# A graph network on one core: index copies at the head of ScalarE's slot, gathers released by the turned rows, paired address loads, loops of two turns

## The edit

The index copy goes to the head of ScalarE's slot and waits for the gathers that read the same index buffer two slots earlier (`s_x_rows`), not for the turned rows. The wait for the turned rows goes to GpSimd, ahead of the first gather of a slot. GpSimd's first gather goes ahead of `part3`, the second stays behind it. Both addresses of a count pair are read in one load, on SyncE and on ScalarE. The two-pair loops of ScalarE and VectorE have two turns in a body.

```diff
@@ SyncE; the same on ScalarE
-            def put(n, k, t):
-                w = sp.value_load(goal[0:1, bass.ds(n, 1)], min_val=0, max_val=NWA + DUMMY - 1)
+            def windows_of(m):
+                return nc.values_load_multi_w_load_instructions(goal[0:1, bass.ds(2 * m, 2)], engines=[mybir.EngineType.SP],
+                                                                min_val=0, max_val=NWA + DUMMY - 1)[1]
+
+            def put(w, k, t):
                 sp.dma_start(adj[:, bass.ds(w, 1), :].rearrange("p o c -> p (o c)"), cnt_bf_rows[:, k, t, :]).then_inc(s_adj_st[k], 16)
...
             def puts(m, k):
                 sp.wait_ge(s_narrowed, m + 3)
                 sp.sem_inc(s_pad, 1)
+                w = windows_of(m)
                 for t in range(2):
-                    put(2 * m + t, k, t)
+                    put(w[t], k, t)
@@ GpSimd
                 if js[0] == 0:
                     pool.wait_ge(s_idx_x, g + 1)
                     pool.sem_inc(s_pad, 1)
+                    pool.wait_ge(s_turned, two_ago(g))
+                    pool.sem_inc(s_pad, 1)
...
             def slot(q, g):
+                gather_x(q, g + 4, (0,))
                 if not (isinstance(g, int) and g == -2):
                     part3(1 - q, g + 3)
-                gather_x(q, g + 4, (0, 1))
+                gather_x(q, g + 4, (1,))
                 rest1(q, g + 4)
                 gather_x(q, g + 4, (2, 3))
@@ ScalarE
             def index_x(i, q, g):
-                act.wait_ge(s_turned, two_ago(g))
+                if not isinstance(i, int) or i >= 1:
+                    act.wait_ge(s_x_rows[q], 16 * G * i)
                 act.copy(idx_slot[:, q, :], idx_src[:, bass.ds(g * G, G)]).then_inc(s_idx_x, 1)
...
             def slot(i, q, pairs, ahead):
                 g = 2 * i + q
+                if within(g + 4):
+                    index_x(i + 2, q, g + 4)
                 if within(g + 1):
                     relu(g + 1, 1 - q)
...
                 if within(g + 2):
                     copies(g + 2, q)
-                if within(g + 4):
-                    index_x(i + 2, q, g + 4)
...
-            with act.Fori(1, TWO // 2 - 1) as i:
+            def turn(i):
                 for q in range(2):
                     slot(i, q, two_pairs(2 * i + q - 1), two_pairs(2 * i + q + 1))
+
+            with act.Fori(0, (TWO // 2 - 2) // 2) as h:
+                turn(2 * h + 1)
+                turn(2 * h + 2)
...
@@ VectorE
-            with dve.Fori(1, TWO // 2) as i:
+            def turn(i):
                 for q in range(2):
                     slot(i, q, two_pairs(2 * i + q), two_pairs(2 * i + q - 1))
+
+            with dve.Fori(0, (TWO // 2 - 1) // 2) as h:
+                turn(2 * h + 1)
+                turn(2 * h + 2)
+            if TWO // 2 % 2 == 0:
+                turn(TWO // 2 - 1)
```

More of the change, by code:

```diff
@@ L385, in _, with put_rest @@
             over_sp = {}
-            def put(n, k, t):
-                w = sp.value_load(goal[0:1, bass.ds(n, 1)], min_val=0, max_val=NWA + DUMMY - 1)
+            def windows_of(m):
+                return nc.values_load_multi_w_load_instructions(goal[0:1, bass.ds(2 * m, 2)], engines=[mybir.EngineType.SP],
+                                                                min_val=0, max_val=NWA + DUMMY - 1)[1]
+            def put(w, k, t):
                 sp.dma_start(adj[:, bass.ds(w, 1), :].rearrange("p o c -> p (o c)"), cnt_bf_rows[:, k, t, :]).then_inc(s_adj_st[k], 16)
-            def put_rest(n, k, t):
-                w = sp.value_load(goal[0:1, bass.ds(n, 1)], min_val=0, max_val=NWA + DUMMY - 1)
+            def put_rest(w, k, t):
                 sp.dma_start(adj_res[:, bass.ds(w, 1), :].rearrange("p o c -> p (o c)"), cnt_res_rows[:, k, t, :]).then_inc(s_adj_res_st[k], 16)
@@ L403, in puts @@
                     for t in range(2):
-                        put_rest(2 * m + t, k, t)
+                        put_rest(w[t], k, t)
                 sp.sem_inc(s_pad, 1)
@@ L677, in _, with windows_of, put, put_rest @@
             over = act.value_load(flag_i[0:1, 0:1], min_val=0, max_val=1)
-            def put(n, k, t):
-                w = act.value_load(goal[0:1, bass.ds(n, 1)], min_val=0, max_val=NWA + DUMMY - 1)
+            def windows_of(m):
+                return nc.values_load_multi_w_load_instructions(goal[0:1, bass.ds(2 * m, 2)], engines=[mybir.EngineType.Activation],
+                                                                min_val=0, max_val=NWA + DUMMY - 1)[1]
+            def put(w, k, t):
                 act.dma_start(adj[:, bass.ds(w, 1), :].rearrange("p o c -> p (o c)"), cnt_bf_rows[:, k, t, :]).then_inc(s_adj_st[k], 16)
-            def put_rest(n, k, t):
-                w = act.value_load(goal[0:1, bass.ds(n, 1)], min_val=0, max_val=NWA + DUMMY - 1)
+            def put_rest(w, k, t):
                 act.dma_start(adj_res[:, bass.ds(w, 1), :].rearrange("p o c -> p (o c)"), cnt_res_rows[:, k, t, :]).then_inc(s_adj_res_st[k], 16)
@@ L752, in _ @@
             slot(0, 1, two_pairs(0), two_pairs(2))
-            with act.Fori(1, TWO // 2 - 1) as i:
+            def turn(i):
                 for q in range(2):
                     slot(i, q, two_pairs(2 * i + q - 1), two_pairs(2 * i + q + 1))
+            with act.Fori(0, (TWO // 2 - 2) // 2) as h:
+                turn(2 * h + 1)
+                turn(2 * h + 2)
+            if TWO // 2 % 2 == 1:
+                turn(TWO // 2 - 2)
             slot(TWO // 2 - 1, 0, two_pairs(TWO - 3), two_pairs(TWO - 1))
```

## The program it belongs to

```python
rad = relu(edge_attr @ W1 + b1) @ W2          # for keys and for values
g = edge_sh @ Wang.T
k, v = (x[src] * g @ Wlin * rad)              # each with its own weights
alpha = einsum('ehq,qk,ehk->eh', q[dst], Wdot, k)
ealpha = exp(alpha - segment_max(alpha, dst)[dst])
attn = ealpha / segment_sum(ealpha, dst)[dst]
x = layernorm(x + segment_sum(attn * v, dst) @ Wout)
for i in range(3):
    h = y + segment_sum(y[src], dst)          # y starts as x
    h = relu(relu(h @ W1[i] + b1[i]) @ W2[i] + b2[i])
    y = gamma[i] * (h - mean(h)) * rsqrt(var(h) + eps) + beta[i]
out = layernorm(x + y)
```

## Baseline

| | |
|---|---|
| time, median of three | 2722.23 us (2715.65 to 2729.54) |
| profiled execution | 2725.38 us, span 2723.6 us |
| busy in the span | PE 80%, DVE 74%, POOL 53%, ACT 49% |
| granted TensorE clock, mean | 0.896 |
| L567, GpSimd, gather | 800 times, 1221 ns each; idle before them 508.1 us, 334.9 us of it for the index copy (L638) |
| L1339, VectorE, mark | 1424 times, 376 ns each |
| L1338, VectorE, mark | 712 times, 338 ns each |
| chain that ended last, by engine | PE 34%, DVE 31%, issue 17%, DVEq 12% |

### One profiled run, no edit

One profiled execution on the slowest core, in us unless ns is written; L12 is line 12 of the kernel. 1 busy time (PEld: TensorE's weight loads), 2 busy tenths in 40 slices (PEclk: granted clock), 3 DMA queues, 4 the chain that ended last, 5 costly groups with the idle time before them and its releaser, 6 DMA issues.

```text
span 2723.6 us, 74380 instructions
## 1 busy us (share of the span) xinstructions
PE 2178.1 (80%) x15819; PEld 1744.0 (64%) x15819; DVE 2003.2 (74%) x5711; ACT 1341.6 (49%) x2995; POOL 1447.7 (53%) x1458
## 2 busy tenths in 40 slices
PE   3268888888888888888888888865288887989895
PEld 2167777777777777777777777764277775444443
DVE  4769999999999999999998777755866667020204
ACT  1057777777787877777877666630100002010101
POOL 4357667666676766676766777720088882000000
PEclk8579999999999989999989999975599998999997
DMA  3454445444444544555544444434177773424241
GB/s 68 56 109 125 122 122 124 123 125 121 124 127 119 126 119 120 126 124 121 124 121 122 119 118 118 116 95 82 30 217 215 213 215 130 189 107 189 112 185 37
DMA packets 395384, 344.08 MB, mean 126 GB/s; under 512 B 284796, under 2 KB 325184, under 8 KB 392639
## 3 DMA queue, kind: packets, MB, share of 16 engines
q1 hardware_dynamic: 252175, 233.47, 31.2%
q0 software_dynamic: 69056, 54.09, 8.9%
q10 hardware_dynamic: 74096, 55.77, 7.3%
HBM read 236.91 MB, written 105.21 MB: 126 GB/s over the span
## 4 chain that ended last, share of the span: by engine, by line
PE 34%; DVE 31%; issue 17%; DVEq 12%; DMA 2%; POOL 2%; ACT 1%; SPq 0%; ACTq 0%; POOLq 0%
PE bank L1071 12%; DVE bufR L1339 7%; PE bank L954 6%; PE bank L942 4%; DVE bufR L1351 4%; DVEq L1508 4%; DVE bufR L1338 3%; PE bank L944 3%; DVE qk L1316 2%; DVE bufR L1346 2%; PE bank L943 2%; DVEq L1339 2%; DVE bufP L1505 1%; DVE bufA L1296 1%; POOL bufA L559 1%
## 5 line engine op out<-in xcount | busy, mean ns | idle before, releaser
L567 POOL DMA_INDIRECT xg<-in_x_dram,idx_slot x800 | 976.7, 1221 | 508.1 <-ACT idx_slot L638 334.9
L942 PE MATMUL bank<-W2c,bufA 128*125 128x192 f32 x1600 | 439.1, 359 | 25.1 <-DVE bufP L1301 23.6
L1339 DVE TENSOR_SCALAR bufR<-iota_pair,mark_mem 125x250 bf16<-125x250 f16 x1424 | 444.7, 376 | 0.0
L954 PE MATMUL bank<-bufR 125*125 125x250 bf16 x1424 | 235.9, 289 | 189.7 <-DVE bufR L1339 112.9
L944 PE MATMUL bank<-Wlv,bufA 128*125 128x128 f32 x1600 | 374.5, 318 | 0.0
L608 POOL TENSOR_TENSOR bufA<-bufR,alpha_em 125x544 f32<-125x544 f32 x224 | 248.7, 1111 | 224.2 <-issue 184.5
L942 PEld LDWEIGHTS bank<-W2c,bufA 128*125 128x125 f32 x1600 | 282.5, 211 | 77.8 <-issue 56.1
L943 PEld LDWEIGHTS bank<-Wlk,bufA 128*125 128x125 f32 x1600 | 314.3, 208 | 0.0
L954 PEld LDWEIGHTS bank<-bufR 125*125 125x125 bf16 x1424 | 153.2, 140 | 237.8 <-issue 142.0
L1037 PE MATMUL bank<-bufA 125*125 125x136 f32 x1792 | 260.3, 289 | 36.5 <-DVE bufP L1505 24.4
L943 PE MATMUL bank<-Wlk,bufA 128*125 128x64 f32 x1600 | 282.9, 261 | 0.0
(11 more groups left out here) (232 smaller groups left out, 3977.6 us busy)
## 6 DMA issues: line engine op xcount, KB each, us to landing
v_table<-bufP SPq DMA_DIRECT2D x200, 272.0 KB
bufR<-v_table SPq DMA_DIRECT2D x112, 272.0 KB, 3.0
bufR<-v_table ACTq DMA_DIRECT2D x112, 272.0 KB, 3.0
alpha_em<-adj SPq DMA_DIRECT2D x9, 3125.0 KB, 11.0
bufA<-adj SPq DMA_DIRECT2D x9, 3125.0 KB, 9.8
bufR<-local_dst SPq DMA_DIRECT2D x224, 125.0 KB, 3.3
adj<-bufR SPq DMA_DIRECT2D x358, 62.5 KB
adj<-bufR ACTq DMA_DIRECT2D x356, 62.5 KB
```

The lines of the kernel that those rows point to most:

```text
L567: pool.indirect_dma_start(xg[:, q * G + j, :], None, x, bass.IndirectOffsetOnAxis(ap=idx_slot[:, q, j:j + 1], axis=0)).then_inc(s_x_rows[q ...
L942: pe.matmul(pair_bank(j // 2)[:, j % 2, 0:DK + D], lhsT=hidT[:, q, e], rhs=W2c[:, :], start=True, stop=True)
L954: mm = pe.matmul(bank[4][0:P, t * PW:(t + 1) * PW], lhsT=ohl[:, k, t, j, :], rhs=ohp[:, k, t, j, :], start=(j == 0), stop=(j == JA - 1))
L1339: oh_pair = dve.tensor_scalar(ohp[:, k, t, j, :], iota_pair[0:P, :], pairA[:, bass.ds(2 * m + t, 1), j], None, ALU.is_equal)
```

## Expected

The prediction took VectorE as the limit in the two-pair slots, busy 379.05 of 400 us. Marks 61 us plus loop ends 10 us, less a third of the 71 us, left about 48 us: 2674 us, range 2625 to 2718 us.

## Measured

New time over old: 0.9664, so faster.

The changed kernel takes 2631.68 us (2627.05 to 2637.17) against 2723.98 us, a ratio of 0.9664 with a 95% interval of 0.9631 to 0.9698: 92 us less. The profiled execution has a span of 2632.8 us.

| | before | after |
|---|---|---|
| up to the first slot | 141.7 | 144.7 |
| 156 slots with two pairs | 1328.3 (8.515 a slot) | 1243.8 (7.973 a slot) |
| 43 slots with one pair | 331.8 | 332.8 |
| all behind them | 921.9 | 911.4 |

What follows compares the result with a forecast made beforehand.

Steps and rivals of the forecast that it cites:

- 10 us from loop ends: VectorE's loops: half as many loop ends, 0.26 us saved at each of 39 ends, 10 us.
- The term for the marks: VectorE's marks in the 156 two-pair slots: one gather collision of 0.39 us fewer per slot, 61 us.
- The first gather: GpSimd's first gather of a slot: starts some 2 us earlier, at the end of VectorE's marks.
- the address loads: ScalarE: one load of addresses less brings the parts a little earlier, and the last two gathers between mark phases; no separate size.
- the give-back: TensorE, 85% busy, is late with counts more often once marks are shorter; a third of the 71 us is lost.
- The rival, gathers that meet the marks more often: Two-pair slots: one collision more per slot with marks and edges' one-hot, 61 us, about 2773 us; slower given 0.11.

Runs made afterwards that it cites:

- run 224: Not a follow-up run: the words say that the weighted sums behind the slots are repeated 224 times, in a loop the change does not touch.

## Looking back

### Why the prediction had the right direction and half the size

The prediction forecast 48 us less: 61 us from VectorE's marks, 10 us from loop ends, and a third of both given back because TensorE would be late; 92 us came.

**The main cause of the gain is that GpSimd's gathers and its tensor operation `part3` moved out of VectorE's marks; alone this gave 61 of the 92 us.** With the new order of index copy, gathers and `part3` alone the kernel took 2661.21 us, a ratio of 0.9773 (0.9741 to 0.9804). VectorE's one-hot instructions with bf16 output, the marks (0.25 to 0.28 us each), stand still while a gather or `part3` comes to its end. Before, 1.48 gathers, 0.70 `part3` and 0.17 `rest1` (another tensor operation of GpSimd) ended inside each slot's marks, and these lost 0.64 us; after, 1.07 gathers, and 0.21 us. Over the 156 slots with two count pairs that is 156 x 0.43 = 67 us; these slots went from 1328.3 to 1276.8 us with the order alone. The order alone also shortened the 43 slots with one pair, by 15.3 us; in the whole change those slots take what they took (331.8 and 332.8 us), so that this part of the 61 us is not among the 92.

Two runs bear the cause out. With the gathers of the later chunks left out, the marks lose 0.25 us, to `part3` alone, and the same 156 slots take 1276.1 us. With the changed kernel's last two gathers held until VectorE has gated its rows, the next chunk's first gather starts 2.3 us in the mean after its rows are turned, nearly as late as in the kernel before (2.8 us; 0.9 us in the changed kernel); one gather a slot still ends in the marks, they lose 0.14 us, and the kernel takes 2624.31 us. So it is not the earlier start that pays, but what the gathers meet. Two things stay open: no run set more collisions into the marks than the kernel before has, and none moved the gathers without `part3`, so what each of the two brought is not shown.

The Trainium skill, "SBUF — State Buffer", section "SBUF: two separate sides", says that VectorE in its two-port modes and GpSimd take turns on one pair of ports, an exclusive lock for a whole instruction. The traces agree that the bf16 marks lose time and the f32 taking of counts (0.47 us whether or not a gather runs) does not; but the marks ran on at their usual steps through most of a gather of 1.22 us and lost 0.14 to 0.22 us a slot where one ended, so the marks are not locked out for the whole gather here.

Not every f32 instruction is spared. VectorE's addition of scores (L1342), f32 with both inputs in SBUF, takes 0.18 us, but 0.45 us where `rest1` (L577) runs beside it, as in the trace after:

```profile
1081.73 0.44 POOL L577 TENSOR_TENSOR bufP<-es,bufP 125x128 f32<-125x128 f32 x1
1081.78 0.45 DVE L1342 TENSOR_TENSOR alpha_em<-alpha_em,part_alpha 125x32 f32 x1
...
1089.62 0.18 DVE L1342 TENSOR_TENSOR alpha_em<-alpha_em,part_alpha 125x32 f32 x1
```

**The term for the marks was right in size, in part by luck.** The prediction took one collision of 0.39 us fewer a slot, 61 us; 0.43 us and 67 us were measured. But they are 1.28 ends fewer at about 0.34 us each, and only 0.41 of them are gathers. The prediction took two gathers to end in each slot's marks and saw neither that these were 1.48, nor that `part3`, which comes right behind the fourth gather, was another 0.70 of a collision, nor that putting it behind the first gather takes it out of the marks too. The first gather did start earlier by about what was forecast (1.8 us in the mean for 2), but the fourth still ends in the marks. That the address loads would help by bringing the parts earlier fell: paired loads alone gave a ratio of 1.0011 (0.9995 to 1.0028), and the gathers' order works without them.

**The step that failed is the give-back.** The prediction let TensorE's counts be late more often and gave back a third, 24 us. With the gathers' order alone that does happen: VectorE's wait for the counts rises from 13.4 us in 600 to 20.9 us in 560, with the granted clock at 0.94 from 600 to 1000 us, a mix of 2.4 GHz and stretches at 1.2 GHz. But the longer loop bodies came on top: with them the clock was 0.98 in the changed kernel, whose wait was 6.8 us, and 0.99 with order and loops alone. In the kernel before, TensorE stands at 0.50, 1.2 GHz, from 1002.40 to 1004.90 us at the least, behind a stretch in which it had waited for VectorE's marks (0.63 us) and counts (0.45 us); within the run of the gathers' order alone, 25 us at full clock hold 83 VectorE instructions and 25 us at 0.93 hold 76. Loops alone took 11 us off the two-pair slots (1328.3 to 1317.3 us); on top of the gathers' order they took 42 us (1276.8 to 1235.0 us).

Where these us lie can be read from the two-pair slots that ran at full clock throughout, counted from one gating to the next, beside the slots with a stretch at 1.2 GHz:

| | slots at full clock, us each | other slots, us each | the others' time above full-clock slots, us |
|---|---|---|---|
| before | 65, 8.26 | 91, 8.69 | 39 |
| loops of two turns alone | 65, 8.22 | 91, 8.61 | 35 |
| order of the gathers alone | 72, 7.87 | 84, 8.45 | 48 |
| order of the gathers and loops | 137, 7.80 | 19, 8.76 | 18 |
| after | 131, 7.80 | 25, 8.87 | 27 |

At full clock the order gives 8.26 - 7.87 = 0.39 us a slot, 61 us, and 9 us of it go back into the slower slots; with the loops on top 30 us come back out of them. So the give-back was 9 us with the order alone, and in the whole change a gain of 12 us. That the 31 us by which the loops brought more on top of the order than alone are mostly the clock's is the reading of these rows; no run held the clock fixed. Why the clock stayed up is open. It is not that TensorE waited less: from 600 to 1160 us it waited 69.6 us for VectorE's marks and counts in 68 slots with the order alone, and 80.2 us in 72 slots with order and loops (its waits with the order alone, then with order and loops: us in total, times, longest):

```profile
PE bank L958 <- DVE bufR L1343: 37.8, 50, 0.9
PE bank L958 <- DVE bufR L1355: 31.8, 69, 0.7
```

```profile
PE bank L964 <- DVE bufR L1349: 40.8, 67, 1.1
PE bank L964 <- DVE bufR L1361: 39.4, 69, 0.9
```

The one-pair slots take a part back, 334.1 us with order and loops instead of 316.5 us with the order alone, at 0.94 instead of 0.97.

**The loops gave less than the 10 us forecast alone, and far more on top of the gathers' order.** Loops of two turns alone gave a ratio of 0.9976 (0.9953 to 0.9999), 6 us: 11 us in the two-pair slots, 6 us more in the one-pair slots, and 11 us less behind all slots, where VectorE's code is the same as before. With the order already in place they took the kernel from 2661.21 to 2622.15 us, 39 us. Longer bodies showed no cost in the two-pair slots.

**The rival, gathers that meet the marks more often, 2773 us,** did not come: the marks met less than half of what they met before (1.07 ends a slot for 2.35).

### What to carry to other kernels

When GpSimd works beside a VectorE that is the limit, do not price its operations by their own idle time: look where they end, and compare the duration of VectorE's short bf16 instructions under them with the undisturbed one (0.62 against 0.27 us here). An order that moves these ends to VectorE's f32 work was worth as much here as leaving the gathers out; but look at the f32 instructions too, since one with both inputs in SBUF lost as well (0.45 for 0.18 us). And before giving back part of a gain to a TensorE that is 85% busy, see how often its clock is at the lower level. Here 84 of 156 slots had such a stretch with the gathers' order alone and 19 with the loops on top, and what was to be given back became a gain.

### What the runs showed of the hardware that was not expected

- A loop that the change does not touch became faster. The weighted sums behind the slots run 224 times over VectorE's L1496 (before), L1518 (after); from the first to the last start it is 289.9 us before, 290.7 us with the gathers' order alone and 290.4 us with the loads alone, but 277.2 us after, 277.9 us with the loops alone and 277.9 us with order and loops. Two of the four steps in its body are shorter (1.61 to 1.48 us and 1.26 to 1.16 us), the same in each turn; its instructions take what they took. From the two pages, before and then after:

```profile
L1496 DVE TENSOR_TENSOR bufA<-bank,dstB 125x500 f32<-125x500 f32 x224 | 151.7, 678 | 91.9 <-PE bank L1037 75.1
```

```profile
L1518 DVE TENSOR_TENSOR bufA<-bank,dstB 125x500 f32<-125x500 f32 x224 | 151.7, 678 | 79.2 <-PE bank L1053 63.6
```

  The only difference that the runs share is the longer code ahead of the loop, on VectorE and ScalarE. Why that helps stays open.
- A tensor operation of GpSimd of 0.43 us can cost the marks as much as a gather of 1.22 us: 0.25 us a slot with one `part3` alone, 0.14 to 0.22 us with one gather. `rest1`, as short, cost less: with 0.78 of it and 0.37 gathers a slot the marks lost 0.15 us.
- In the changed kernel a further wait on GpSimd, met before it was reached, cost nothing: 2633.0 us in one execution, against 2631.68 us.
